# Eight-core Mamba kernel, in front of the first scan: three bands summed on GpSimd, SiLU read straight from the banks, dt products in other banks, the x1 loads later in SyncE's queue

## The edit

VectorE no longer sums bands 1, 0 and 2; GpSimd does, in the same form of instruction, counted by a semaphore of its own. SiLU of the first chunk is taken from the PSUM banks instead of from copies, and the x projection waits for each half of it. The two dt products of the first chunk go to two banks of `u_ps`, the first of them ahead of the flip of B. In SP's queue the taps and main convolution weights are loaded at the start instead of behind the bands, and the 32 loads of x1 stand behind the store of B and C, the three moves of B's parts and the first three loads of C. At the place of TensorE's `center(0, 0)` nothing is changed.

```diff
--- before.py
+++ after.py
@@ -134,6 +134,7 @@
 LAST_TURNS = {"sum": 3, "gate": 2, "z0_mean": 3, "z0_var": 2, "z0_pad": 6, "z1_mean": 7, "z1_var": 3, "z1_pad": 7}
 FIRST_HALVES = ((1, 0), (1, 1), (0, 0), (0, 1), (2, 0), (2, 1), (3, 0), (3, 1))
 BANDS_MADE = (1, 0, 2, 3)
+POOL_BANDS = BANDS_MADE[:-1]
 BANDS_DONE = sorted(range(BANDS), key=lambda k: max(FIRST_HALVES.index((k, half)) for half in range(2)))
 
 
@@ -203,12 +204,13 @@
 
 FIRST_USES = [("gn_mean", "raw_first"), ("gn_var", "raw_first"), ("first_squares", -1), ("gn_shift", "x1_first"),
               ("center", -1), ("var", -1), ("x", -1, 0), ("x", -1, 1), ("z", -1, 0), ("z", -1, 1),
-              ("xproj", -1), ("flip_b", -1), ("dt", -1, 0), ("dt", -1, 1), ("flip_dtx", -1, 0), ("flip_dtx", -1, 1)]
+              ("xproj", -1), ("dt", -1, 0), ("flip_b", -1), ("dt", -1, 1), ("flip_dtx", -1, 0), ("flip_dtx", -1, 1)]
 LAST_USES = ([("out_last", 0), ("gn_mean", "z0_last"), ("gn_var", "z0_last")]
              + [("gn_mean", "z1_last"), ("gn_var", "z1_last")])
 ALL_USES = ([(0, use) for use in FIRST_USES]
             + [(image, use) for b in range(B) for c in range(NC) for s in range(S) for image, part, use in tensor_extras(b, c, s)
                if part == n_parts(use) - 1] + [(B, use) for use in LAST_USES])
+ALL_USES = [use for use in ALL_USES if use[1][:2] != ("dt", -1)]
 
 NTH_USE = [{use: n for n, use in enumerate([u for u in ALL_USES if bank_of(u[1]) == bank])} for bank in range(2)]
 NORM_ORDER = [use[1] and (b, use[1]) for b, use in ALL_USES if use[0] == "gn_mean"]
@@ -362,7 +364,8 @@
         setup_a = sem("setup_a")
         setup_p = sem("setup_p")
         raw_edges_zero = sem("raw_edge_rows_zero")
-        conv_weights_in = sem("convolution_weights_in")
+        conv_main_in = sem("convolution_taps_in")
+        conv_weights_in = sem("convolution_edge_weights_in")
         proj_filled = sem("proj_ps_filled")
         proj_emptied = sem("proj_ps_emptied")
         side_filled = sem("side_ps_filled")
@@ -428,11 +431,15 @@
         first_max = sem("first_bands_maxima_steps")
         band_ready = sem("first_band_maxima_ready")
         first_total = sem("first_x1_total")
+        first_silu = sem("first_x_silu")
+        first_dt = sem("first_dt_product")
+        first_dt_read = sem("first_dt_read")
         first_norm_steps = sem("first_x1_norm_steps")
         first_scaled = sem("first_maxima_scaled_by_scalar")
         first_tokens_out = sem("first_tokens_out")
         x1_first_in = sem("x1_first_tokens_in")
-        first_sum = sem("first_bands_summed")
+        first_sum = sem("first_last_band_summed")
+        pool_sum = sem("first_bands_summed_by_pool")
         first_rows_out = [sem(f"first_band_out{k}") for k in range(BANDS)]
 
         block = ctx.enter_context(nc.Block())
@@ -648,7 +655,10 @@
 
         def wait_first(engine, k, half):
 
-            engine.wait_ge(first_sum, FIRST_HALVES.index((k, half)) + 1)
+            if k in POOL_BANDS:
+                engine.wait_ge(pool_sum, POOL_BANDS.index(k) + 1)
+            else:
+                engine.wait_ge(first_sum, half + 1)
 
         def raw_maxima(engine, k, step, tall, pairs, columns):
 
@@ -720,11 +730,12 @@
             load(gamma[:, :], scan_w["gamma"])
             load(beta[:, :], scan_w["beta"])
 
-            def load_convolution_weights():
-
-                sp.dma_start(conv_in[:, 144:192], const["taps"]).then_inc(conv_weights_in, 16)
-                for n in range(2):
-                    sp.dma_start(conv_in[:, 72 * n:72 * (n + 1)], conv_w[f"main{n}"]).then_inc(conv_weights_in, 16)
+            sp.dma_start(conv_in[:, 144:192], const["taps"]).then_inc(conv_main_in, 16)
+            for n in range(2):
+                sp.dma_start(conv_in[:, 72 * n:72 * (n + 1)], conv_w[f"main{n}"]).then_inc(conv_main_in, 16)
+
+            def load_edge_weights():
+
                 sp.wait_ge(edge_zero, 3)
                 for n in range(2):
                     with nc.allow_non_contiguous_dma(reason="a few weights, once"):
@@ -816,14 +827,14 @@
             for k in BANDS_DONE[2:]:
                 store_x1_rows(None, k)
             sp.sem_inc(x1_rows_out, BANDS * 16)
-            load_convolution_weights()
-            for k in BANDS_DONE:
-                load_first_x1(sp, k)
+            load_edge_weights()
             sp.wait_ge(setup_p, SETUP_P)
             store_c(0, -1)
             move_parts(0, -1)
             for at in range(C_RING):
                 load_c(at)
+            for k in BANDS_DONE:
+                load_first_x1(sp, k)
             for b in range(B):
                 for c in range(NC):
                     for s in range(S):
@@ -900,7 +911,13 @@
                 pool.tensor_tensor(u_t[:, ut_slot(POOL, b, c, s)], dtx_t[:, c % 2],
                                    b_t[:, c % 2, :, s:s + 1].broadcast_to([P, TB, DI]), ALU.mult).then_inc(ut_by_pool, 1)
 
-            pool.wait_ge(first_sum, len(FIRST_HALVES))
+            for n, k in enumerate(POOL_BANDS):
+                pool.wait_ge(first_scaled, n + 1)
+                every = slice(0, R)
+                pool.tensor_tensor(patch_rows(first_x1[k], every, "p r (q w) -> p r q w"), patch_rows(widest[k], every, "p r (w q) -> p r q w"),
+                                   patch_rows(band_of_raw(k), every, "p r (w q) -> p r q w"), ALU.add).then_inc(pool_sum, 1)
+            pool.wait_ge(pool_sum, len(POOL_BANDS))
+            pool.wait_ge(first_sum, 2)
             pool.sem_inc(dil, DIL)
             start_ahead(pool, hc_done)
             for b in range(B):
@@ -1090,6 +1107,22 @@
                 act.activation(zs[:, (c + 1) % 2, 1], bank[:, :], ACT.Silu).then_inc(emptied, 1)
                 act.preload_act_table_set(LOG_EXP)
 
+            def first_silus():
+
+                for half in range(NH):
+                    bank, filled, emptied = banks[bank_of(("x", -1, half))]
+                    act.wait_ge(filled, used(0, "x", -1, half))
+                    act.activation(xc[:, half], bank[:, :], ACT.Silu, bias=conv_bias[:, half:half + 1]).then_inc(emptied, 1)
+                    act.wait_ge(emptied, read(0, "x", -1, half))
+                    act.sem_inc(first_silu, 1)
+                for half in range(NH):
+                    bank, filled, emptied = banks[bank_of(("z", -1, half))]
+                    act.wait_ge(filled, used(0, "z", -1, half))
+                    act.activation(zs[:, 0, half], bank[:, :], ACT.Silu).then_inc(emptied, 1)
+                    act.wait_ge(emptied, read(0, "z", -1, half))
+                act.sem_inc(silu_done, 1)
+                act.preload_act_table_set(LOG_EXP)
+
             def split_hi(b, c):
 
                 act.wait_ge(proj_filled, used(b, "xproj", c))
@@ -1103,16 +1136,23 @@
 
             def softplus_in(b, c, half):
 
-                bank, filled, emptied = banks[bank_of(("dt", c, half))]
-                act.wait_ge(filled, used(b, "dt", c, half))
+                if c == -1:
+                    bank, emptied = u_ps[:, U_RING - NH + half], first_dt_read
+                    act.wait_ge(first_dt, half + 1)
+                else:
+                    bank, filled, emptied = banks[bank_of(("dt", c, half))]
+                    act.wait_ge(filled, used(b, "dt", c, half))
                 act.activation(xz[:, 0, half], bank[:, :], ACT.Abs, bias=dt_bias[:, half:half + 1])
                 act.activation(xz[:, 1, half], bank[:, :], ACT.Relu,
                                bias=dt_bias[:, half:half + 1]).then_inc(emptied, 1)
 
             def softplus_log(b, c):
 
-                for half in range(NH):
-                    act.wait_ge(banks[bank_of(("dt", c, half))][2], read(b, "dt", c, half))
+                if c == -1:
+                    act.wait_ge(first_dt_read, NH)
+                else:
+                    for half in range(NH):
+                        act.wait_ge(banks[bank_of(("dt", c, half))][2], read(b, "dt", c, half))
                 act.activation(xz[:, 0], xz[:, 0], ACT.Exp, scale=-1.0).then_inc(exp_done, 1)
                 act.wait_ge(exp_done, chunk(b, c + 1))
                 act.activation(xz[:, 0], xz[:, 0], ACT.Ln, bias=1.0).then_inc(ln_done, 1)
@@ -1337,7 +1377,7 @@
             whole_norm(0, "raw_first")
             near = g_center[:, X1:X1 + 1]
             first_step(act.activation(near, g_mean[:, RAW:RAW + 1], ACT.Identity, bias=g_shift[:, RAW:RAW + 1]))
-            for n, k in enumerate(BANDS_MADE[:-1]):
+            for n, k in enumerate(POOL_BANDS):
                 act.wait_ge(band_ready, n + 1)
                 act.activation(widest[k], widest[k], ACT.Copy, scale=g_rstd[:, RAW:RAW + 1]).then_inc(first_scaled, 1)
             for k, half in FIRST_HALVES:
@@ -1353,14 +1393,11 @@
             layer_norm(0, -1)
             prepare_selectors()
             act.preload_act_table_set(SILU_SET)
-            for half in range(NH):
-                copy_x(0, -1, half)
-            copy_z(0, -1, 0)
-            silus(0, -1)
```

(31 more changed lines are left out.)

## What the kernel has to compute

```python
# x: (16, 8, 256, 256) f32
x = x + dilate3x3(_gn(x))                 # x1: maximum over a 3x3 window, plus the input
x = x + mamba(_gn(x1))                    # over tokens of 4x4 pixels, 128 channels, 4096 tokens per image
x = x + conv3x3(_gn(x)); x = x + conv3x3(_gn(x))

# mamba, inner width 256, 32 states
u = layernorm(u) * gamma + beta
x_in, z = split(u @ in_proj.T)
xc = silu(conv1d(x_in, 4 taps) + conv_b)
dt, B, C = split(xc @ x_proj.T)           # 8, 32, 32
dt = softplus(dt @ dt_proj.T + dt_b)
h_t = h_(t-1) * exp(dt_t * A) + (dt_t * xc_t) * B_t ;  y_t = sum_states(h_t * C_t)
y = (y + xc * D) * silu(z) ;  out = y @ out_proj.T
```

## Baseline

| | |
|---|---|
| time, median of 3 | 1709.14 us (1707.03 to 1716.88) |
| profiled execution, its time | 1705.84 us |
| its span, slowest core | 1702.5 us (cores: 1685.8 to 1702.5) |
| busy: PE, DVE, ACT, POOL | 86%, 89%, 85%, 84% |
| mean granted TensorE clock | 0.954 of full speed on the slowest core |
| L921 POOL, states times C, 128x1024 | 512 times, mean 2154 ns |
| L1891 DVE, scan, 128x512 | 896 times, mean 1257 ns |

### One profiled run, no edit

The page is one execution under the profiler, slowest core; times in us unless marked ns, Lnnn a source line. Parts: engine busy times, 40 slices in busy tenths (PEclk is TensorE's granted clock), DMA queues, the critical chain, the costliest instruction groups (busy, mean ns, idle before and its releaser), DMA issues. The chain is left out here.

```text
span 1702.5 us, 26994 instructions; the slowest of 8 cores (1685.8 to 1702.5 us)
## 1 busy us (share of the span) xinstructions
PE 1459.5 (86%) x8882; PEld 1131.4 (66%) x8882; DVE 1513.7 (89%) x1366; ACT 1443.3 (85%) x2781; POOL 1427.6 (84%) x935
## 2 busy tenths in 40 slices
PE   2798888889898898889897989999888999878786
PEld 1466676667676667777676767767676776766642
DVE  7489899999999999999999989999988999999622
ACT  4699999889999899999899998989998898988330
POOL 0089899999999899999999988999998899999500
PEclk9899999989999999999999999999999999999888
DMA  4433232332323333336335332423233232334412
GB/s 119 109 112 107 90 106 87 97 100 89 110 94 106 91 100 98 110 100 129 96 108 129 105 106 87 121 77 109 90 93 98 87 106 82 105 112 130 107 30 68
DMA packets 135482, 170.28 MB, mean 100 GB/s; under 512 B 49320, under 2 KB 65968, under 8 KB 135344
## 3 DMA queue, kind: packets, MB, share of 16 engines
q1 hardware_dynamic: 132656, 165.69, 33.8%
q10 hardware_dynamic: 2688, 2.89, 0.7%
HBM read 148.86 MB, written 14.94 MB: 96 GB/s over the span
## 5 line engine op out<-in xcount | busy, mean ns | idle before, releaser
L921 POOL TENSOR_TENSOR hc<-h,c_sb 128x1024 f32<-128x1024 f32 x512 | 1098.2, 2154 | 36.4 <-issue 18.5
L1891 DVE TENSOR_TENSOR_SCAN h<-decay,carry,u_ps 128x512 f32<-128x512 f32 x896 | 1072.7, 1257 | 47.0 <-PE u_ps L1517 30.8
L1165 ACT ACTIVATE decay<-dt,a_neg 128x512 f32<-128x512 f32 x1024 | 670.3, 710 | 16.4 <-DVE h L1891 10.8
L1517 PE MATMUL y_ps<-ident,hc 128*128 128x128 f32 x4096 | 587.3, 287 | 7.5 <-POOL hc L921 6.9
L1517 PEld LDWEIGHTS y_ps<-ident,hc 128*128 128x128 f32 x4096 | 552.7, 207 | 19.1 <-POOL hc L921 10.6
L1517 PEld LDWEIGHTS u_ps<-ident,u_t 128*128 128x128 f32 x2816 | 338.1, 147 | 179.7 <-issue 96.0
L1517 PE MATMUL u_ps<-ident,u_t 128*128 128x128 f32 x2816 | 406.9, 285 | 52.6 <-DVE h L1891 37.5
L1153 ACT ACTIVATE u_t<-dtx_t,b_t 128x256 f32<-128x256 f32 x960 | 406.7, 496 | 12.5 <-PE u_ps L1517 11.8
L900 POOL TENSOR_TENSOR u_t<-dtx_t,b_t 128x1024 f32<-128x1024 f32 x112 | 213.7, 1908 | 79.8 <-ACTq L1140 79.8
L1874 DVE TENSOR_TENSOR u_ps<-dtx,u_ps 128x1024 f32<-128x1024 f32 x160 | 193.9, 1212 | 16.4 <-PE u_ps L1730 15.6
L1891 DVE TENSOR_TENSOR_SCAN h<-decay,u_ps 128x512 f32<-128x512 f32 x128 | 146.2, 1197 | 11.8 <-PE u_ps L1517 6.1
(11 more groups left out here) (243 smaller groups left out, 1224.2 us busy)
## 6 DMA issues: line engine op xcount, KB each, us to landing
c_sb<-bc_dram SPq DMA_DIRECT2D x512, 256.0 KB, 3.2
x_dram<-x SPq DMA_DIRECT2D x16, 256.0 KB, 4.0
padded<-x SPq DMA_DIRECT2D x12, 256.0 KB, 4.2
edge<-padded SPq DMA_DIRECT2D x72, 32.0 KB
x_dram<-decay SPq DMA_DIRECT2D x4, 512.0 KB, 3.9
bc_dram<-cen SPq DMA_DIRECT2D x16, 128.0 KB, 3.8
x_dram<-z SPq DMA_DIRECT2D x4, 512.0 KB, 4.5
z<-x_dram SPq DMA_DIRECT2D x4, 512.0 KB, 7.3
```

The costliest lines, as they stand in the source:

```text
L921: pool.tensor_tensor(hc[:, at % HC_RING], h[:, at % H_RING], c_sb[:, at % C_RING, :].unsqueeze(2).broadcast_to([P, T, NH]), ALU.mult).then ...
L1165: act.activation(decay[:, index(b, c, s) % DECAY_RING, half], dt[:, c % 2, half], ACT.Exp, scale=a_neg[:, at:at + 1]).then_inc(a_made, 1)
L1517: return pe.matmul(dst, src, ident[:, :], is_transpose=True, skip_group_check=True, **flags)
L1891: dve.tensor_tensor_scan(h[:, at % H_RING, :, place], decay[:, at % DECAY_RING, place], u_ps[:, u_slot(at, place)], start, ALU.mult, ALU.a ...
```

## A guess before measuring

It took one chain of waiting engines to bound the kernel up to the first scan, VectorE and GpSimd nearly full behind. State 1 6 us later, less 1 to 2 given back, made +4 to +5 us: 1713.5 us, range 1705 to 1719.

## On the chip

The kernel now needs 0.82% more time.

The changed kernel took 1724.62 us (median of 8 runs, from 1720.12 us) against 1710.01 us before. The ratio is 1.0082, with a 95% interval of 1.0061 to 1.0103: about 14 us slower. Two of the eight runs, 1788.5 and 1812.3 us, had the cores of one die at a clearly lower clock, and the ratio leaves them out. The profiled execution took 1725.47 us; its cores spanned 1706.3 to 1723.7 us.

The account below looks back on a forecast made before the run.

Parts of the forecast that it names:

- the gain in front of them: Start up to the first scan: the first scan begins near 77 us, 9 us earlier than before.
- The loads hold center: TensorE's center at state 0 waits for 32 x1 loads landing near 91.8 us; state 1 about 94 us, 6 us later.
- VectorE saves 5.9 us of sums: Ahead of the last band: VectorE drops sums of 3.9 and 2.0 us, GpSimd takes 2.2 to 2.6 each; 6.8 us off.
- TensorE's turns between the bands: TensorE's turns between bands close up, counted within the 6.8 us taken off the part before the last band.
- SiLU and the dt products: Before the first scan: SiLU from the banks gives 0.3 us; dt products not waiting for B's split give about 1.8.
- The anchor: Start positions counted from: first scan near 77 us is 9 us earlier; state 1 about 94 us instead of 87.86.
- GpSimd gives 1 to 2 us back behind the wait: At state 1: GpSimd has its first product done by then and may give back 1 to 2 us.

## Looking back

### Why the prediction was wrong: the late loads did what was said, and the gain in front of them never came

The main cause of the loss is that the 32 loads of x1 stand behind the loads of C in SP's queue. TensorE's `center`, the start of the projection for the second chunk, stands at state 0 and waits for all of them, and everything of state 1 is fed behind it on the same engine. In the changed kernel TensorE waits 13.8 us there. This move alone, made in the kernel before, cost 10.8 us (ratio 1.0063, interval 1.0033 to 1.0093) and set VectorE's state 1 back by 13.3 us, from 84.9 to 98.2 (medians of the cores); put back in the changed kernel, it brought state 1 forward by 12.9 us. It won nothing in exchange: with the loads moved alone, the store of B and C left SP 4.4 us earlier, and the first scan came at 82.9 us as against 82.8.

The forecast was 1713.5 us, in a range of 1705 to 1719, and the time was 1724.6.

- *The loads hold center.* Right. I had 16.7 us to issue 32 loads and 2.7 us to land; the changed kernel shows 15.97 us and 2.8. Center was expected about when the last landed, near 92 us; it began at 97.7, because the loads began at 79.3 and not at 72.4. Those 6.9 us are what the gain in front of them, the next step, failed to give.
- *VectorE saves 5.9 us of sums, GpSimd makes them in 2.2 to 2.6 us beside it, and the part is 6.8 us shorter.* This is the step that failed. The sums took 4.5 to 4.7 us on GpSimd, and each of the three VectorE steps that met one took 3.7 us longer (0.69 became 4.40). With the sums given back to VectorE alone, the first scan came 3.8 us earlier. A gain of 6.8 was a loss of 3.8. Of the 6.8 us, 5.9 stood on rows of VectorE's sums, and the 0.9 for TensorE's turns between the bands on none. I had taken the price from a GpSimd product that reads in plain order, and had not asked whether the two engines can work at once on operands that all lie in SBUF.
- *Why they get in each other's way.* The trace shows waiting in turn: the step of 0.69 us begun at 38.84 ends at 43.24, just after GpSimd's sum (38.03 to 42.69). The sum in turn began while VectorE's step of 1.23 us, from 37.58 to 38.81, was under way, and took 4.66 us. In a kernel where the sums ran with nothing of VectorE beside them, VectorE's steps took 1.23 and 0.69 us, while a sum still took 4.00 us. VectorE's scan, which reads one operand from PSUM, shows nothing of the kind: the first one, most of it with GpSimd idle, took 1.22 us, and the 128 of its form took 1196 ns in the mean, with GpSimd busy 84% of the span. The Trainium skill, page "SBUF — State Buffer", section "Who interferes with whom", says that a VectorE instruction with two inputs in SBUF contends with a GpSimd instruction that reads SBUF, and that the one that comes first blocks the other to its end; the trace agrees, with 4.40 us against 0.69.
- *Why the sum itself is long.* With nothing of VectorE beside it, in patch order, where neighbouring elements of both inputs lie four floats apart, it took 4.00 us, in plain order 2.35: a factor of 1.7. The Trainium skill, page "GPSIMD Engine Reference", section "7. Performance pitfalls for Q7 kernels", has, for kernels on GpSimd's own cores, reads with a step over 8 bytes at about 1.5 times the cost per element; the direction agrees, the measured factor is larger.
- *SiLU and the dt products: 0.3 and 1.8 us.* Right in size. VectorE's wait ahead of dt fell from 6.1 to 7.5 us to 4.2, and TensorE began the x projection 1.9 us behind the start of z's second half instead of 2.4, on every core. The kernel with the sums and the loads put back, which keeps these and the early weights, has state 1 at 82.4 us against 84.9, 2.5 us earlier; its time, 0.11% less, is not told from nothing.
- *The anchor.* I put the first scan and state 1 by the slowest core of the kernel before, 85.9 and 87.9 us. That core was the latest of the eight there; the median is 82.8 and 84.9. The end of the loads of C, from which I took the start of the x1 loads, was on the same core only 0.8 us behind the median (79.9 against 79.2). So the step from before to after was counted some 2 us too small.
- *GpSimd gives 1 to 2 us back behind the wait.* Hardly. From VectorE's first operation of state 1 to the second of its kind behind it are 13.7 us by the timeline of the changed kernel (100.23 to 113.89) and 14.0 us before (87.86 to 101.90): 0.4 us.

By the medians state 1 moved so: 2.5 us gained by the small parts, then 5.6 lost by the sums on GpSimd (82.4 to 88.0), then 12.9 by the loads (88.0 to 100.9), 16.0 us in all. Taken in the other order it is 14.6 for the loads (82.4 to 97.0) and 3.9 for the sums (97.0 to 100.9): with the loads in front, late bands also make them hold the store of B and C, which costs another 1.7 us. In time only the loads' share is clear of noise. With the sums back on VectorE and the loads left late the ratio fell from 1.0082 to 1.0055, and with the loads in front from 1.0028 to 0.9989, and each time the two intervals overlap.

By the ratio the time is 14 us longer, with 10 to 18 us in its interval, which holds the 16. From state 1 to the end the median core took 1608.9 us before, 1607.8 with the late loads alone and 1615.0 in the changed kernel. The clock of the two dies was 0.955 and 0.958, 0.953 and 0.957, and 0.951 and 0.950. With the loads and the sums both put back it took 1623.2 us at 0.938 and 0.941. So a longer rest stands beside a lower clock here; whether the change has a share in the clock was not shown.

### What to carry to other kernels

When a transfer is moved back in a queue, look for the first instruction of an in-order engine that waits for it, and for what stands behind that instruction; here 32 loads took 16 to 18 us of the queue. Before an elementwise operation goes to GpSimd to relieve VectorE, look at what VectorE runs at that moment: here, where both read two operands from SBUF, they took turns, and the saving became a loss. Price GpSimd by the access order that it will have, and read the start of a phase on all cores, not on the slowest alone.

### What the runs showed of the hardware that was not expected

- A patch-order sum of 128x1024 f32 on GpSimd alone took 4.00 us, the same in plain order 2.35 us. VectorE took 1.98 us for the patch-order sum.
- A VectorE maximum of 0.69 us became 4.40 us beside such a sum, the same in both bands; GpSimd's two sums took 9.08 us instead of 8.00, so it waited for VectorE too.
- Eight cores that run the same program reached state 1 of the kernel before between 84.5 and 87.9 us, and that of the changed kernel between 98.9 and 103.4.
